# Probabilities normalised and placed on the diagonal of 128x128 blocks, with 16 attended products that give the rows transposed

### What is the reference?

```python
scores = jnp.einsum('bhqd,bhkd->bhqk', qh, kh) * inv_sqrt_d
scores = jnp.where(causal, scores, jnp.finfo(scores.dtype).min)
attn = jax.nn.softmax(scores, axis=-1)
out = jnp.einsum('bhqk,bhkd->bhqd', attn, vh)
out = out.transpose(0, 2, 1, 3).reshape(b, sq, H)
return out @ Wout.T
...
# a0: the values u
u = jax.scipy.linalg.solve_triangular(A, v.transpose(0, 2, 1, 3), lower=True)
attn = jax.nn.softmax(sc, axis=-1)
o = jnp.einsum('bhij,bhjd->bihd', attn, u).reshape(B, T, HID)
return o @ Wo
```

### What does the change do?

The exponentials are summed and multiplied by the reciprocals on VectorE before they are transposed in 32x32 blocks. ScalarE then copies the four groups of 32 rows into `p_bd`, zeroed once, so that each head has a 128x128 matrix with four blocks on its diagonal. Sixteen products take a head's values (128 rows by 32 columns) as the stationary operand and stream the head's 128 columns of `p_bd`; the result lies transposed in the PSUM bank, so the division of the attended rows and their transposes on TensorE are left out. The product of tile g now stands in slot g+1, behind its scores, in all four attentions. The residual moves to the slot after, the weight preparation on VectorE behind the queries and keys, and a few tiles share memory (`pT` with the scores, `beta_raw` and the output bias with the exponentials).

```diff
+            def place_p(g):                      # ScalarE
+                if is_attn(g):
+                    a = attn_index(g)
+                    act.wait_ge(p_T, a + 1)
+                    if a:
+                        act.wait_ge(pv_mm, a)
...
+                    for b in range(BPT):
+                        rows = slice(S * b, S * (b + 1))
+                        last = nc.scalar.activation(p_bd[rows, :, rows], heads(pT)[rows, :, :], ACT.Copy)
+                    last.then_inc(p_ready, 1)
...
             def a0_slot(g):                      # ScalarE
                 quant_quarter(*BESIDE_SOLVE[quarter_at(g + 1, 0)])
+                place_p(g)
                 take_v(g + 1)
...
-            def o_norm(g):                       # VectorE
...
-                    nc.vector.tensor_tensor(heads(o_sb[:]), heads(ps[:, B_O, :]), per_head(rden[:, 0, :]),
-                                            ALU.mult).then_inc(o_ready, 1)
...
+            def probabilities(g):                # VectorE
+                dve.wait_ge(exp_done, attn_index(g) + 1)
+                e = heads(ex[:, 0, :])
+                step(nc.vector.tensor_reduce(den[:, 0, :], e, AX_X, ALU.add))
                 step(nc.vector.reciprocal(rden[:, 0, :], den[:, 0, :]))
+                step(nc.vector.tensor_tensor(e, e, per_head(rden[:, 0, :]), ALU.mult))
+                nc.vector.transpose(pT, ex[:, 0, :]).then_inc(p_T, 1)
...
             def slot(g):                         # VectorE
-                if attends_late(g - 1):
-                    residual(g - 2)
-                    sum_p()
-                o_norm(g - 1)
+                residual(g - 2)
+                stats_next(g)
                 if is_attn(g):
                     alibi_shift(g) if kind(g) == "a1" else causal_shift(g)
+                split_o(g - 1)
...
                 if is_attn(g):
-                    transpose_p(g)
-                split_o(g - 1)
-                if is_attn(g):
-                    sum_p()
+                    probabilities(g)
...
-                for name in PREPARE_AT.get(g, ()):
-                    prepare(name)
                 rotate_q(g + 1)
                 take_q(g + 1)
...
                 take_k(g + 1)
...
+                for name in PREPARE_AT.get(g, ()):
+                    prepare(name)
                 take_a(g + 2)
...
-            def o_transpose(g):                  # TensorE
...
             def attend(g):                       # TensorE
...
-                blocks(col(ps[:, B_O, :]), col(pT), rhs).then_inc(pv_mm, 1)
+                for h in range(NH):
+                    m, r = divmod(h, NH // KT)
+                    values = LU[:, h, 0:S] if kind(g) == "a0" else v_sb[:, g % 2, S * h:S * (h + 1)]
+                    last = nc.tensor.matmul(ps[S * r:S * (r + 1), B_O, P * m:P * (m + 1)], values, p_bd[:, h, :],
+                                            start=True, stop=True)
+                last.then_inc(pv_mm, 1)
...
             def a0_slot(g):                      # TensorE
-                issue(q, 4)
-                if attends_late(g - 1):
-                    attend(g - 1)
                 issue(q)
...
+                attend(g - 1)
...
-                if g == A0[0]:
-                    issue(k, 8)
+                issue(k, 8 if g == A0[0] else 4)
                 solve_step(g, 0)
-                o_transpose(g - 1)
-                if g > A0[0]:
-                    issue(k, 8)
+                issue(k)
                 solve_step(g, 1)
-                issue(k)
                 issue(beta_project(g + 1))
-                if last_solve(g):
-                    issue(y, 4)
+                issue(y, 4)
                 solve_step(g, 2)
                 issue(y, 4)
                 score_qk(g)
...
-                issue(y, 3)
+                issue(y)
                 last_solve_step(g)
-                issue(y)
                 if not last_solve(g):
-                    issue(v, 4)
+                    issue(v, 5)
                     score_kk(g + 1)
                     issue(v)
...
             def slot(g):                         # TensorE
                 if is_attn(g) and g != 3 * TILES:
                     score(g)
+                attend(g - 1)
                 issue(q_project(g + 1))
...
-                o_transpose(g - 1)
                 issue(k_project(g + 1))
...
-                if is_attn(g) and not attends_late(g) and g != 3 * TILES:
-                    attend(g)
```

More of the change, by code:

```diff
@@ L159, in build @@
         scale_bc = sb("scale_bc", [P, H])
-        bias_bc = sb("bias_bc", [P, 2, H])
+        ffn_bias_bc = sb("ffn_bias_bc", [P, H])
         gu_scale = sb("gu_scale", [P, 2, MT])
         small_bc = sb("small_bc", [P, 2, NH])
-        beta_raw = sb("beta_raw", [P, KT, NH])
         beta_w = sb("beta_w", [P, 2, KT, NH], F32R)
@@ L182, in build @@
         ex = sb("ex", [P, 2, H])
+        beta_raw = ex[:, 1, 0:KT * NH].rearrange("p (k n) -> p k n", k=KT)
+        out_bias_bc = ex[:, 1, :]
+        pT = sc[:, 0, :]
         row_max = sb("row_max", [P, 2, NH])
@@ L186, in build @@
         lrow = sb("lrow", [P, NH])
-        pT = sb("pT", [P, H])
-        o_sb = sb("o_sb", [P, H])
+        p_bd = sb("p_bd", [P, NH, P])
         o_hi = sb("o_hi", [P, KT, P], F32R)
@@ L209, in build @@
         f0_vec_loaded, a1_vec_loaded = sem("f0_vec_loaded"), sem("a1_vec_loaded")
+        out_bias_loaded = sem("out_bias_loaded")
         f0_scales_ready = sem("f0_scales_ready")
@@ L233, in build @@
             sem("u0_ready"), sem("lt_ready"), sem("solve_mm"), sem("u_next"), sem("lk_ready"), sem("u_done"))
-        p_ready, pv_mm, o_ready = sem("p_ready"), sem("pv_mm"), sem("o_ready")
-        o_T, o_hi_ready, o_lo_ready, y_mm = sem("o_T"), sem("o_hi_ready"), sem("o_lo_ready"), sem("y_mm")
+        p_cleared, p_T, p_ready, pv_mm = sem("p_cleared"), sem("p_T"), sem("p_ready"), sem("pv_mm")
+        o_hi_ready, o_lo_ready, y_mm = sem("o_hi_ready"), sem("o_lo_ready"), sem("y_mm")
         x_new = sem("x_new")
@@ L279, in last_solve @@
             return g == A0[-1]
[L281 to L287, removed]
         def f1_at(g, first):
@@ L408, in _ @@
             sp.dma_start(xres[:, 3:TILES, :], xv[:, 3:TILES, :]).then_inc(x_loaded[2], 16)
-            sp.dma_start(beta_raw[:], vec["Wb"].rearrange("(k p) n -> p k n", p=P)).then_inc(beta_raw_loaded, 16)
+            sp.dma_start(beta_raw, vec["Wb"].rearrange("(k p) n -> p k n", p=P)).then_inc(beta_raw_loaded, 16)
             load_unit(2)
@@ L422, in _ @@
             sp.wait_ge(w_ready, UNIT["down2"] + 1)
-            sp.dma_start(bias_bc[:, 0, :], vec["out_b"].partition_broadcast(P)).then_inc(a1_vec_loaded, 16)
-            sp.dma_start(bias_bc[:, 1, :], vec["ffn_b"].partition_broadcast(P)).then_inc(a1_vec_loaded, 16)
+            sp.dma_start(ffn_bias_bc[:], vec["ffn_b"].partition_broadcast(P)).then_inc(a1_vec_loaded, 16)
             for j in range(UNIT["a1q"], len(UNITS)):
                 load_unit(j)
+                if j == UNIT["a1q"]:
+                    sp.wait_ge(fused, MT * TILES // CHUNK)
+                    sp.dma_start(out_bias_bc, vec["out_b"].partition_broadcast(P)).then_inc(out_bias_loaded, 16)
             ov = out.rearrange("(t p) d -> p t d", p=P)
@@ L451, in add_bias @@
                 pool.wait_ge(xn_ready, LN_AT[g] + 1)
-                nc.gpsimd.tensor_tensor(xres[:, g % TILES, :], xres[:, g % TILES, :], bias_bc[:, 1, :],
+                nc.gpsimd.tensor_tensor(xres[:, g % TILES, :], xres[:, g % TILES, :], ffn_bias_bc[:],
                                         ALU.add).then_inc(bias_added, 1)
@@ L465, in add_out_bias @@
                 if g == stage_tiles("a1")[0]:
-                    pool.wait_ge(a1_vec_loaded, 48)
+                    pool.wait_ge(out_bias_loaded, 16)
+                    pool.wait_ge(a1_vec_loaded, 32)
                 pool.wait_ge(xn_ready, LN_AT[g] + 1)
-                nc.gpsimd.tensor_tensor(xres[:, g % TILES, :], xres[:, g % TILES, :], bias_bc[:, 0, :],
+                nc.gpsimd.tensor_tensor(xres[:, g % TILES, :], xres[:, g % TILES, :], out_bias_bc,
                                         ALU.add).then_inc(out_bias_added, 1)
@@ L478, in _ @@
             load_ctx(1)
+            nc.gpsimd.memset(p_bd[:], 0.0).then_inc(p_cleared, 1)
             pool.wait_ge(pool_consts, 2)
@@ L581, in split_o @@
                     a = attn_index(g)
-                    act.wait_ge(o_T, a + 1)
+                    act.wait_ge(pv_mm, a + 1)
                     if a:
                         act.wait_ge(y_mm, a)
-                    nc.scalar.activation(o_hi[:], ps[:, o_bank(g), :].rearrange("p (k t) -> p k t", k=KT),
+                    nc.scalar.activation(o_hi[:], ps[:, B_O, :].rearrange("p (k t) -> p k t", k=KT),
                                          ACT.Copy).then_inc(o_hi_ready, 1)
+            def place_p(g):
[4 more added lines that the diff above has]
+                        act.wait_ge(pv_mm, a)
+                    else:
```

(120 more changed lines are left out.)

26 lines of the change are left out of this document (1 added, 25 removed).

### What did one profiled run look like?

One profiled execution on the slowest core, in us unless ns is written; L12 is line 12 of the kernel. 1 busy time (PEld: TensorE's weight loads), 2 busy tenths in 40 slices (PEclk: granted clock), 3 DMA queues, 4 the chain that ended last, 5 costly groups with the idle time before them and its releaser, 6 DMA issues.

```text
span 717.4 us, 34021 instructions
## 1 busy us (share of the span) xinstructions
PE 686.3 (96%) x15588; PEld 576.6 (80%) x15588; DVE 539.1 (75%) x1031; ACT 280.8 (39%) x504; POOL 112.3 (16%) x201
## 2 busy tenths in 40 slices
PE   7899998999999899997999999999999999999997
PEld 6787887787887787785989999997887787888875
DVE  5999866788888776886595454557999876777776
ACT  5534324535535525344393433443543211122112
POOL 3312121120120210200001010111220411232114
PEclk9999999999999999999899999999999999999999
DMA  9432100002200101020130030011330000000001
GB/s 304 125 104 91 62 7 3 7 5 63 63 5 4 46 20 62 5 62 5 60 119 30 1 132 1 5 59 32 102 124 7 3 4 3 3 3 17 16 17 74
DMA packets 16653, 33.31 MB, mean 46 GB/s; under 512 B 2048, under 2 KB 2176, under 8 KB 16512
## 3 DMA queue, kind: packets, MB, share of 16 engines
q1 hardware_dynamic: 15856, 29.95, 12.5%
q0 software_dynamic: 512, 1.05, 0.8%
q10 hardware_dynamic: 144, 0.15, 0.1%
HBM read 29.05 MB, written 2.10 MB: 43 GB/s over the span
## 4 chain that ended last, share of the span: by engine, by line
PE 90%; issue 3%; DVE 3%; ACT 1%; DMA 1%; POOL 1%; SPq 0%; DVEq 0%; ACTq 0%; POOLq 0%
PE ps L1236 15%; PE ps L1238 14%; PE ps L1240 14%; PE ps L1632 12%; PE ps L1383 10%; PE ps L1469 9%; PE ps L1646 6%; PE ps L1270 3%; PE ps L1404 2%; PE ps L1443 2%; PE ps L1371 2%; PE ps L1414 1%; DMA xres<-x 1%; ACT kT_bd L621 0%; DVE stats L837 0%
## 5 line engine op out<-in xcount | busy, mean ns | idle before, releaser
L1236 PE MATMUL ps<-wt,a_hi 128*128 128x512 f32 x252 | 104.1, 413 | 0.7 <-issue 0.7
L1238 PE MATMUL ps<-wt,a_hi 128*128 128x512 f32 x252 | 101.5, 403 | 0.0
L1240 PE MATMUL ps<-wt,a_lo 128*128 128x512 f32 x252 | 100.8, 400 | 0.0
L1469 PEld LDWEIGHTS ps<-solve 32*32 32x32 f32 (+2 forms) x5120 | 65.4, 105 | 24.2 <-issue 21.0
L1469 PE MATMUL ps<-solve 32*32 32x64 f32 (+3 forms) x5120 | 73.3, 207 | 11.3 <-issue 10.0
L1632 PE MATMUL ps<-a_hi,wt 128*128 128x256 f32 x320 | 79.4, 288 | 0.6 <-issue 0.3
L1632 PE MATMUL ps<-a_lo,wt 128*128 128x256 f32 x320 | 79.0, 283 | 0.0
L487 POOL TENSOR_SCALAR norm<-mean_var 128x1 f32<-128x1 f32 x48 | 11.9, 249 | 426.4 <-DVE mean_var L838 426.0
L577 ACT ACTIVATE ex<-sc 128x512 f32<-128x512 f32 x32 | 20.2, 632 | 117.3 <-DVE sc L859 117.2
L1632 PEld LDWEIGHTS ps<-a_hi,wt 128*128 128x128 f32 x320 | 61.2, 191 | 1.1 <-DVE sc L1191 0.5
L1632 PEld LDWEIGHTS ps<-a_lo,wt 128*128 128x128 f32 x320 | 61.6, 192 | 0.2
(11 more groups left out here) (136 smaller groups left out, 1451.3 us busy)
## 6 DMA issues: line engine op xcount, KB each, us to landing
raw<-gate_w SPq DMA_DIRECT2D x3, 1024.0 KB, 5.2
raw<-up_w SPq DMA_DIRECT2D x3, 1024.0 KB, 5.4
raw<-down_w SPq DMA_DIRECT2D x3, 1024.0 KB, 5.5
raw<-a_wqkv SPq DMA_DIRECT2D x3, 1024.0 KB, 5.0
raw<-x_wo SPq DMA_DIRECT2D x2, 1024.0 KB, 6.3
raw<-a_wo SPq DMA_DIRECT2D x2, 1024.0 KB, 5.4
out<-xres SPq DMA_DIRECT2D x8, 256.0 KB, 2.0
xres<-x SPq DMA_DIRECT2D x1, 1280.0 KB, 10.8
```

The lines of the kernel that those rows point to most:

```text
L1236: nc.tensor.matmul(dst, hi(k), w_hi_of(k), start=(k == 0), stop=False)
L1238: nc.tensor.matmul(dst, hi(k), w_lo_of(k), start=False, stop=False)
L1240: last = nc.tensor.matmul(dst, lo(k), w_hi_of(k), start=False, stop=(k == nk - 1))
L1469: last = nc.tensor.matmul(solve_out[rows, h, 0:n], LT[used, S * h:S * (h + 1)], LU[used, h, 0:n], start=True, stop=True)
```

### What were the times without the change?

| what | before |
|---|---|
| time, median of 3 runs | 723.12 us |
| the profiled execution: its time, its span | 719.57 us, 717.4 us |
| TensorE busy | 686.3 us (96%) |
| TensorE weight loads (they overlap the products) | 576.6 us (80%) |
| VectorE busy | 539.1 us (75%) |
| ScalarE busy | 280.8 us (39%) |
| GpSimd busy | 112.3 us (16%) |
| chain that ended last | TensorE 90%, issue 3%, VectorE 3%, ScalarE 1% |

### What was expected?

TensorE was taken to bound the kernel, busy 686.3 of 717.4 us. Gains of 2.3 + 0 + 2.3 + 4.6 + 1, about 10 us, gave 713 us, range 703 to 720.

### Did it help?

New time over old: 1.0123, so slower.

The changed kernel took 732.46 us (median of 4 runs, 730.53 to 733.94) against 723.01 us for the kernel before (4 runs): a ratio of 1.0123, with a 95% interval of 1.0079 to 1.0166. The forecast was 713 us. The profiled execution took 731.2 us, with a span of 729.4 us.

A forecast was written before the change was run, and what follows sets the result against it.

The forecast's parts named there:

- the 0.57 us forecast: In each attention tile, the 16 new products replace 1.58 us of TensorE work with 1.01 us; 18.2 us in all.
- The step that failed: In both cross-attentions and the second self-attention, ScalarE's placing copies, 2.3 us a tile, fit behind the scores.
- The term that was mis-sized: In the solve stage, the longer way to placed probabilities delays the triangular solve by about the product's saving: 0.
- The forecast's way to the slower side: Copies delay values and masked key scores over 2 us in eight solve slots; cross-attention gains nothing: near 730 us, chance 0.07.
- The tail: At the kernel's end, a little gain was expected, counted as 1 us in the sum.
- VectorE's exchange of one pass for another: In attention tiles, normalisation moves from the product to the exponentials, one pass for another; no time was counted.

### Why was the prediction wrong?

**The main cause.** The change made the kernel 1.2% slower because ScalarE's four placing copies a tile (0.628 us each, 80.3 us in all) stand, in that engine's fixed order, ahead of work that VectorE and TensorE need soon: the splits of the next tile, the next values and the key exponentials. With one copy in place of four the kernel took 713.87 us, 17 us less than with four and 1.1% less than the kernel before. With one copy that releases the product and three more of the old size behind it, into a buffer that nobody reads, it took 727.86 us: 15 of the 17 us are ScalarE's time, not the product's wait for its operand. The way is seen in the first cross-attention (x0): VectorE waits 6.1 us there for ScalarE's splits and 0.6 us with the single copy, and with it x0 is 5.1 us shorter.

VectorE's sum, reciprocal and multiplication ahead of the transposition count too: with them left out and four copies kept the kernel took 719.95 us, 12 us less than the change; with them only moved behind the transposition, 729.09 us. How much of the 12 us the change brought is not shown, because the kernel before had these passes at another place.

**What was right.** The sixteen products hold TensorE for 1.01 us, as the like-shaped head scores did, and the four transposes are gone; TensorE's busy time fell by 13.9 us even though a longer part of it ran at the lower clock level. Where TensorE waits for nothing the saving is even larger than the 0.57 us forecast: such an x0 slot took 10.71 us before and takes 9.88 us with the single copy. The gain was there and did not arrive.

**The step that failed:** "In the attention slots of x0, x1 and a1 they fit behind the scores, because the product is now wanted one slot later." It followed the copies forward to the product alone. They do nearly fit for the product: in an x0 slot it waits 0.31 us. What doesn't fit is what stands behind them on ScalarE, the splits of the next tile and of the context: VectorE waits for them up to 1.9 us at a time, and its own half of the split, which TensorE's query products read, comes later. So x0 lost 2.4 us where 2.3 were forecast to be gained, and the second cross-attention (x1) lost 2.2 where 2.3 were to be gained. In the second self-attention (a1) the step held: a1 gained 2.4 of 4.6 us, and with the single copy no more (105.7 and 106.0 us, against 108.1 before). What took the rest of its gain stays open.

**The term that was mis-sized:** the solve stage (a0), whose change the forecast put at 0, lost 9.0 us. TensorE's idle time there grew by 6.6 us, and 4.5 of these lie in one place, at the end of the stage: the last attended product waits 5.45 us, before 0.95, for the whole way from the exponentials to the placed probabilities, with no other work of TensorE to fill the wait. Its busy time grew by 2.4 us where the forecast took 4.6 off, with the granted clock at 0.96 instead of 0.99. With one copy instead of four this stage was 11.5 us shorter, 5.4 of them idle time and 6.1 busy time.

The forecast's way to the slower side (copies that delay the values and the masked key scores in every solve slot by over 2 us, eight times) gave about 730 us, near the measured time, and had a chance of 0.07. That it came so near is partly luck. A delay of over 2 us is not seen in every slot: counted from attended product to attended product, the first five of the eight solve slots took 145.6 us with four copies and 142.1 with one, the last three 90.1 and 81.7. The cross-attentions, which that way left unchanged, lost 4.6 us. The tail, put at a gain of 1 us, lost 3.4 us; no run here takes that loss apart, and with one copy and without VectorE's three passes the tail was still 32.2 us long against 29.9 before.

**VectorE's exchange of one pass for another** was counted as free. In number it is (1031 instructions in both kernels), but VectorE's busy time rose by 13.5 us, from 539.1 to 552.6, and the sum and the division now stand ahead of the transposition. An x0 slot that splits weights grew from 10.7 to 11.1 us, with VectorE busy for 10.7 of them: once VectorE fills a slot, the slot can't take the 0.6 us that TensorE offers.

**What the busy share says.** The Trainium skill, "Perfetto Trace Analysis", section "Identifying the Most-Contended Engine", takes an engine's occupancy as the measure for VectorE and ScalarE and says to optimise the busiest engine first. By that section alone ScalarE, at 50% of the span after the change, would be left alone. This case's runs differ: ScalarE's share fell from 50% to 42% with the single copy, and 17 us went with it.

**The clock.** TensorE's granted clock went to the 1.2 GHz level more often: read in stretches of 2 us it fell to about half in seven places where there had been three, and it was 0.95 of full speed over x0 (0.98 before) and 0.96 over a0 (0.99 before). One stretch, 24.4 to 35.0 us at 0.53, followed 2.4 us in which TensorE was busy for 0.02 us. With dummy products in that idle stretch and in the one at the end of a0 the clock stayed up there, but in x0 it fell behind the next wait instead (0.50 from 36 to 38 us), x0 was no shorter, and the kernel took 728.72 us, 2 us less than the change at the limit of what the runs resolve. In x0, then, the falls cost little, because TensorE waits for other engines anyway. In a0 their price may be larger: the 6.1 us of busy time that the stage loses with the single copy go with a clock of 0.99 instead of 0.96. The other falls in a0 were not filled, so how much of this is a cost of its own stays open.

### What carries over to other kernels?

Before work is moved from the bottleneck engine to an idle one, look at what stands behind it in that engine's program and who needs it, not only at who needs the moved work: a half-idle engine with a fixed order can set the time. To tell the two apart, release the consumer of the moved work early and keep the engine busy as long as before. Look also at the end of a stage, where nothing is left to hide a longer way. Where the receiving engine pays by instruction and row length, count instructions: four copies of 32 rows cost four times one copy of 128.

### What did the runs show of the hardware?

A copy on ScalarE costs the same for 32 rows of 512 elements as for 128 rows: 628 ns in both forms. The Trainium skill, "ScalarE: Activation LUTs", section "What ACT_TABLE_LOAD costs", gives 186 ns + 0.833 ns for each element along a row, an estimate of 612 ns here; the trace's 628 ns agrees within 3%.

Sixteen float32 products of 128 rows by 32 columns with 128 columns streamed take 1.01 us, against 1.22 us for 64 products of 32x32 blocks in the kernel before (44.66 to 45.88 us), although three quarters of each 128x128 matrix of probabilities are zeros.

Filling an idle stretch of TensorE with dummy products kept its clock at the full level (1.00 against 0.53 in the stretch from 24 to 35 us). The products then ran into the next wait, of 2.32 us, the clock fell behind that one (0.50 from 36 to 38 us), and the stage was no shorter (96.3 against 96.2 us).
